# One sequence of drain and tiles per engine, one-hot tile tables, and first-layer statistics and bias sums at step ends

## The chip, the cores and the metric

The kernel runs on one core of a Trainium2 chip. Its engines are TensorE (PE, matrix products into PSUM), VectorE (DVE), ScalarE (ACT), GpSimd (POOL) and SyncE (SP, DMA issue); each works through its own queue in order, and semaphores tie the queues together. The metric is the time of one execution in device microseconds (us), lower is better. Before the change it is 266.42, the median of three runs.

## The reference, cut to what matters

Sixteen blocks of 128 rows of 128 numbers (x) go through cross-attention with eight heads against a context of the same shape, then through a mixture of sixteen experts in which every row uses its three best. Both have a residual, all is float32.

```python
def reference(x, ctx, Wq, Wk, Wv, Wo, bo, gate, W1, b1, W2, b2):
    q, k, v = heads(layernorm(x) @ Wq), heads(ctx @ Wk), heads(ctx @ Wv)
    x = x + merge(softmax(q @ k.T * 64 ** -0.5) @ v) @ Wo + bo
    h = layernorm(x)
    p = softmax(h @ gate)                       # 16 experts
    w = p on its 3 largest, divided by their sum
    y_e = relu(h @ W1[e] + b1[e]) @ W2[e] + b2[e]
    return x + sum over e of w[e] * y_e
```

## The kernel before

All of it is one function, `xattn_moe`, with a program for each engine, written out by hand; the order of the work is the order of the code. `pipeline(step)` runs step i for i = 0 to 18. In step i, PE computes the scores of block i (`s_ps`, L1176), the value product of block i-1 (`oT_ps`, L1187), the projections of block i+1 (L1068, L1083), transposes the second norm of block i-2 (L1196), its gate logits (L1204), the output projection of block i-1 (`o_ps`, L1216), a running count of rows per expert for block i-3 (`count`, L1096), and the transpositions of block i's probabilities (L1090). DVE takes the row maxima of the scores (`smax`, L717), multiplies the probabilities by their inverse sums in two halves (L998), adds the residual (`x1`, L941), takes its statistics up to the variance (`ve2`, L970) and chooses experts and slots. POOL raises the variance to the power -1/2 (`rstd`, L533). ACT does the exponentials (L600) and copies PSUM to SBUF.

**The first norm.** The statistics of x (`stats1`, L699 to L706) come in five groups of 1, 3, 4, 4 and 4 blocks. DVE does all five ahead of step 0. POOL raises each group's variances (L491) and then adds `bo` to x for all blocks (`xbo`, L502), sets zeros for fillings (L509), and goes on to the steps.

**Lists.** For every block, POOL scatters the normalised rows, with gate weight and destination, into one list per expert in HBM: three indirect DMAs a block (`list_k`, L517), the last ones in steps 16 to 18. Between them POOL takes `rstd` of the last block, and ahead of the last block's three it writes the fillings (L564) that pad each list to whole tiles of 128 rows.

**Tiles.** The lists are cut into 64 tiles. The tile step s transposes tile s (`xT_ps`), does the second layer of tile s-4 (`y_ps`), the first layer of tile s-1 (`h_ps`) and transposes the hidden values of tile s-2 on PE; DVE adds the biases (`hid`, `y_sb`), ACT copies, applies the relu and the gate weight (`yg`), and POOL scatters the rows to `results` (L573). Which expert a tile belongs to stands in a table: engines read it into registers (TENSOR_LOAD) to address the weights. There are two tables. `table_a` holds the first 16 tiles, which are full after eleven blocks; it is worked out on DVE in steps 13 to 15 by running sums and comparisons. `table` holds the rest and is worked out on DVE after step 18. The first 16 tiles run as `early_step`, four to six of them inside steps 16 to 18, with one PSUM bank each for `xT`, `hT` and `y`. The other 48 run in a hardware loop of 16 tile steps a turn, with two banks each, 16 buffers `xt`, and one TENSOR_LOAD of 20 values a turn on PE, on DVE and on SP:

```python
            with eng.Fori(1, TURNS) as turn:
                steps(turn, UNROLL * turn + EARLY, range(UNROLL))
```

At the end SP and ACT wait for all scatters, load the results back in eight pieces, DVE adds them, and SP writes the output.

Of the kernel before, what the change touches and what calls it, by code (L numbers as in the profile page):

```python
# [10 lines left out]
F32 = mybir.dt.float32  # L11
# [7 lines left out]
P = 128  # L19
# [4 lines left out]
def xattn_moe(nc, x, ctx_in, wq, wk, wv, wo, bo, gate, w1, b1, w2, b2, out):  # L24
# [9 lines left out]
    NG = len(STARTS) - 1  # L34

# [12 lines left out]
    UNROLL = 16  # L48
    TILES = -(-TILES_MAX // UNROLL) * UNROLL
    TURNS = TILES // UNROLL - 1  # L50

    EARLY = UNROLL
    SURE = 11
    assert (SURE * N * TOP_K - E * (P - 1)) // P >= EARLY and TILES_MIN > EARLY

    PER = 16 // UNROLL

# [9 lines left out]
    assert TILES <= P and H == 2 * P and E == B  # L67
# [5 lines left out]
    with ExitStack() as ctx:  # L73
# [10 lines left out]
        x_sb = sb("x_sb", [P, B, D])  # L84
        xbo = sb("xbo", [P, B, D])
        x1 = sb("x1", [P, B, D])
        wq_sb = sb("wq_sb", [P, HID])
        wk_sb = sb("wk_sb", [P, HID])
        wv_sb = sb("wv_sb", [P, HID])
# [4 lines left out]
        neg_half = sb("neg_half", [P, GRP])  # L94

# [28 lines left out]
        tile_row = sb("tile_row", [P, 1])  # L124
# [17 lines left out]
        filled = sb("filled", [P, E], I32)  # L142
        tiles_i = sb("tiles_i", [P, E], I32)
        tiles_f = sb("tiles_f", [P, E])
        ones_f = sb("ones_f", [P, E])
        ends = sb("ends", [P, E])
        passed = sb("passed", [P, E])
        starts = sb("starts", [P, E])
        entry = sb("entry", [P, 2])
        t_start = sb("t_start", [P, 1])  # L150
        t_expert = sb("t_expert", [P, 1])

        table = sb("table", [1, 2, LAG2 + P + UNROLL], I32)
        earlier_p = sb("earlier_p", [P, E, P // PART], BF16)
# [3 lines left out]
        full_ends = sb("full_ends", [P, E])  # L158
        full_passed = sb("full_passed", [P, E])
        full_starts = sb("full_starts", [P, E])  # L160
        full_expert = sb("full_expert", [P, 1])
        full_start = sb("full_start", [P, 1])
        full_off = sb("full_off", [P, 1])
        full_entry = sb("full_entry", [P, 2])
        table_a = sb("table_a", [1, 2, LAG2 + EARLY], I32)
        clipped = sb("clipped", [P, E + 1])
        taken = sb("taken", [P, E + 1])
        next_base = sb("next_base", [P, E])
        row_base = sb("row_base", [P, 1])
        left = sb("left", [P, E])  # L170
        step_of = sb("step_of", [P, E])
# [4 lines left out]
        bufs = range(UNROLL)  # L176
        xt = [sb(f"xt{j}", [P, ROW]) for j in bufs]
# [18 lines left out]
        xn2T = [sb(f"xn2T{p}", [P, N]) for p in two]  # L196

# [10 lines left out]
        xT_ps = [t_ps, o_ps]  # L208
        h_ps = [q_ps[:, 0:HS, :].rearrange("p c n -> p (c n)"), k_ps[:, 0:HS, :].rearrange("p c n -> p (c n)")]
        hT_ps = [v_ps[:, 0:H].rearrange("p (c n) -> p c n", c=HS), oT_ps[:, 0:HS, :]]  # L210
        y_ps = [s_ps[0][:, 0, :], s_ps[1][:, 0, :]]

        xT_early = oT_ps[:, 0, :]
        hT_early = s_ps[1][:, 0:HS, :]
        y_early = s_ps[0][:, 0, :]
# [81 lines left out]
        tab_step = sem("tab_step")  # L297
        filled_done = sem("filled_done")
# [1004 lines left out]
```

## Time and profile before

| | us |
|---|---|
| median of 3 runs | 266.42 (266.2 to 267.15) |
| the profiled execution | 266.11 |
| its span, first to last instruction | 264.3 |

| stretch of the span, us | what runs |
|---|---|
| 0 to 10 | loads, first projections |
| 10 to 45 | scores of block 0 to scores of block 4 |
| 45 to 128 | steps 4 to 14 |
| 128 to 161.5 | step 15, drain of the last blocks, first tiles |
| 161.5 to 246.4 | tiles, up to the end of the last scatter |
| 246.4 to 264.3 | results back, sums, output |

Over the span PE is busy 221.1 us (84%), DVE 177.7, ACT 161.8 and POOL 145.3. These shares are averages over stretches with different limits, so the profile is read stretch by stretch: which engine is idle there, and what ended its wait. In a row of the timeline, the first number is the start, the second the duration, and the bracket the idle time of that engine just before with what ended it. Busy time of PE counts its products as pipelined, and POOL's rows are rough.

### The profile page before, as it was taken

To read this page: it belongs to the slowest core of one execution; us is meant where nothing else is said; L and a number is where in the kernel's file an instruction comes from. 1 tells how busy PE (TensorE), PEld (TensorE's weight loads), DVE (VectorE), ACT (ScalarE), POOL (GpSimd) and SP (SyncE) were. 2 spreads that over 40 slices of the span, in tenths; PEclk is the share of its full clock that TensorE was granted. 3 is DMA by queue.
4 is the path that set the end of the run, shared out by engine and by line. 5 is a ranking of instruction groups with operands and counts; after the bars stand their busy time and mean duration, and the time that the engine had idled before them with its cause. 6 is when DMAs were issued, how large, how long until landed. Compare 5 with 4: busy or idle time off the path is not lost.

```text
span 264.3 us, 6213 instructions
## 1 busy us (share of the span) xinstructions
PE 221.1 (84%) x1773; PEld 186.6 (71%) x1774; DVE 177.7 (67%) x689; ACT 161.8 (61%) x610; POOL 145.3 (55%) x180
## 2 busy tenths in 40 slices
PE   7929999999999999999778578969989998996000
PEld 7718788888888888888566467848879987994000
DVE  1784778988888889889994375534545554563086
ACT  2363899888888898888841235644666675664000
POOL 2399000455566655555456547775776776777200
PEclk9986999999999999999955589997999999999655
DMA  7802498222222211501016214433343443311395
GB/s 217 231 0 53 120 368 258 56 80 74 82 82 80 81 45 54 156 23 34 30 50 158 55 54 182 109 104 90 84 121 86 102 117 82 89 50 55 113 380 170
DMA packets 32014, 28.91 MB, mean 109 GB/s; under 512 B 4208, under 2 KB 29424, under 8 KB 31600
## 3 DMA queue, kind: packets, MB, share of 16 engines
q1 hardware_dynamic: 24816, 17.12, 23.6%
q0 software_dynamic: 3728, 8.46, 9.5%
q10 hardware_dynamic: 3440, 2.97, 3.5%
q8 instruction: 14, 0.23, 0.4%
q14 instruction: 16, 0.13, 0.2%
HBM read 17.97 MB, written 10.57 MB: 108 GB/s over the span
## 4 chain that ended last, share of the span: by engine, by line
PE 71%; DVE 14%; DMA 4%; issue 4%; ACT 3%; POOL 1%; DVEq 1%; SPq 1%; POOLq 0%; ACTq 0%
PE s_ps L1109 8%; PE s_ps L1176 7%; PE oT_ps L1187 6%; PE o_ps L1216 6%; PE q_ps L1068 5%; PE k_ps L1068 4%; PE v_ps L1083 4%; PE q_ps L1116 4%; PE k_ps L1116 4%; DVE x L1051 4%; PE s_ps L1138 4%; PE k_ps L1090 3%; PE q_ps L1090 2%; PE v_ps L1121 2%; PE oT_ps L1121 2%
## 5 line engine op out<-in xcount | busy, mean ns | idle before, releaser
L517 POOL DMA_INDIRECT lists<-xrow,slot x48 | 54.5, 1136 | 43.9 <-DVE xrow L745 33.7
L573 POOL DMA_INDIRECT results<-yg,xt x64 | 61.3, 958 | 23.6 <-issue 16.2
L600 ACT ACTIVATE prob<-s_ps,nmax 128x128 f32<-128x128 f32 x128 | 45.4, 372 | 15.1 <-DVE nmax L721 15.1
L614 ACT ACTIVATE yg<-y_sb,xt 128x128 f32<-128x128 f32 x48 | 19.3, 402 | 20.8 <-DVE y_sb L771 20.4
L1109 PE MATMUL s_ps<-w_sb,hidT 128*128 x192 | 29.7, 277 | 1.5 <-ACT hidT L617 1.5
L771 DVE TENSOR_TENSOR y_sb<-s_ps,b_sb 128x128 f32<-128x128 f32 x48 | 14.0, 292 | 22.3 <-PE s_ps L1109 22.1
L717 DVE TENSOR_REDUCE smax<-s_ps 128x4 f32<-128x512 f32 x32 | 22.3, 696 | 9.4 <-PE s_ps L1176 9.4
L600 ACT ACTIVATION_READ_ACCUMULATOR prob<-s_ps,nmax 128x1 f32 x128 | 26.8, 209 | 0.0
L1109 PEld LDWEIGHTS s_ps<-w_sb,hidT 128*128 128x128 f32 x192 | 25.2, 191 | 2.2 <-issue 2.2
L998 DVE TENSOR_TENSOR prob<-prob,rsum 128x512 f32<-128x512 f32 x32 | 23.6, 738 | 1.1
L533 POOL TENSOR_TENSOR rstd<-ve,neg_half 128x1 f32<-128x1 f32 x16 | 9.2, 574 | 21.2 <-DVE ve L970 20.9
L1176 PE MATMUL s_ps<-kT,qT 64*128 64x128 f32 x256 | 19.5, 294 | 0.0
L1216 PE MATMUL o_ps<-wo_sb,oT 128*128 128x128 f32 x128 | 19.1, 294 | 0.0
L1068 PE MATMUL q_ps<-xcT,wq_sb 128*128 128x128 f32 x128 | 18.5, 288 | 0.4 <-ACT xcT L684 0.4
L1187 PE MATMUL oT_ps<-probT,v 128*64 128x128 f32 x256 | 18.6, 290 | 0.0
L1176 PEld LDWEIGHTS s_ps<-kT,qT 64*128 64x128 f32 x256 | 16.3, 196 | 2.8 <-issue 2.8
L1068 PEld LDWEIGHTS q_ps<-xcT,wq_sb 128*128 128x128 f32 x128 | 15.5, 191 | 3.2 <-issue 3.1
L1068 PE MATMUL k_ps<-xcT,wk_sb 128*128 128x128 f32 x128 | 17.6, 282 | 0.0
L1068 PEld LDWEIGHTS k_ps<-xcT,wk_sb 128*128 128x128 f32 x128 | 17.0, 206 | 0.0
L1216 PEld LDWEIGHTS o_ps<-wo_sb,oT 128*128 128x128 f32 x128 | 16.4, 201 | 0.1
L1083 PE MATMUL v_ps<-wv_sb,xcT 128*128 128x512 f32 x32 | 16.4, 594 | 0.0
L1187 PEld LDWEIGHTS oT_ps<-probT,v 128*64 128x64 f32 x256 | 14.6, 144 | 1.9 <-issue 0.2
(178 smaller groups left out, 536.4 us busy)
## 6 DMA issues: line engine op xcount, KB each, us to landing
xt<-lists SPq DMA_DIRECT2D x64, 65.0 KB, 1.9
w_sb<-in_L_ffn_W SPq DMA_DIRECT2D x32, 128.0 KB, 2.6
b_sb<-in_L_ffn_b SPq DMA_DIRECT2D x1, 2048.0 KB, 8.3
prod_sb<-results SPq DMA_DIRECT2D x4, 384.0 KB, 6.6
prod_sb<-results ACTq DMA_DIRECT2D x4, 384.0 KB, 7.6
lists<-filling ACTq DMA_DIRECT2D x1, 1040.0 KB, 11.0
b_sb<-in_L_ffn_b SPq DMA_DIRECT2D x1, 1024.0 KB, 12.1
results<-yg,xt POOLq DMA_INDIRECT x64, 2.2
```

The source lines that it names most:

```text
L517: pool.indirect_dma_start(lists, bass.IndirectOffsetOnAxis(ap=slot[b % 2][:, k:k + 1], axis=0), xrow[b % ROWS][:, k, :], None).then_inc(li ...
L573: pool.indirect_dma_start(results, bass.IndirectOffsetOnAxis(ap=xt[j][:, DEST:DEST + 1].bitcast(I32), axis=0), yg[j][:, :], None).then_inc ...
L600: last = nc.scalar.activation(prob[p][:, g, c, :], s_ps[g][:, c, :], ACT.Exp, bias=nmax[p][:, g, c:c + 1], scale=SCALE, accum_out=psum_row ...
L717: nc.vector.tensor_reduce(smax[p][:, g, :], s_ps[g][:, :, :], AX_X, ALU.max).then_inc(smax_done, 1)
L998: nc.vector.tensor_tensor(prob[p][:, g, :, :], prob[p][:, g, :, :], rsum[p][:, g, :, None].to_broadcast([P, HC, N]), ALU.mult).then_inc(re ...
L1068: last = nc.tensor.matmul(to[:, c, :], w[:, c * P:(c + 1) * P], xcT[p][:, which, :], start=True, stop=True)
L1083: nc.tensor.matmul(v_ps[:, :], xcT[p][:, 1, :], wv_sb[:, :], start=True, stop=True).then_inc(t_v, 1)
L1109: last = nc.tensor.matmul(y_ps[k], hidT[k][:, c, :], w2_sb[:, bass.ds(expert(LAG2), 1), c, :].rearrange("p a d -> p (a d)"), start=(c == 0 ...
L1116: nc.tensor.matmul(h_ps[k], xtT[k][:, :], w1_sb[:, bass.ds(expert(LAG1), 1), :].rearrange("p a h -> p (a h)"), start=True, stop=True).then ...
L1176: last = nc.tensor.matmul(s_ps[g][:, c, :], qT[p][rows, c, :], kT[p][rows, c, :], start=True, stop=True)
L1187: last = nc.tensor.matmul(oT_ps[g * DH:(g + 1) * DH, c, :], v[q][:, h], probT[q][:, g, c, :], start=True, stop=True)
L1216: last = nc.tensor.matmul(o_ps[:, P:P + D], oT[q][:, c, :], wo_sb[:, c, :], start=(c == 0), stop=(c == HC - 1))
```

## The change

It does two things together.

*The start.* Groups 2 to 4 of the statistics move from ahead of step 0 to the ends of steps 0, 1 and 2 (`stats1(i + 2)`), each followed on POOL by its `rstd1_of`. The bias sum moves from POOL to DVE, four blocks at the ends of steps 0 to 3 (`add_bias`). The fillings' zeros are set half by POOL between its first two `rstd1_of` and half by a copy on ACT.

*Drain and tiles.* `pipeline` runs 16 steps in place of 19. What steps 16 to 18 did, and all tile steps, stand after it as one written sequence on each engine; the loop is gone. There is one `tile_step(s)` for all tiles, of which there are now 63. PSUM banks become two for `xT` and `hT` from tile 6 on and for `y` from tile 10 on. Each tile has its own `xt` buffer, so SP no longer waits for a scatter before it loads a tile; these buffers lie over arrays of the first half (x, its weights, probabilities). PE and DVE read their registers for four tiles at a time (`GROUP`), SP for sixteen. The tables are worked out with one-hot rows: for pairs of expert and index of a tile, minimum, maximum and sums give the step of each pair, a comparison with the step numbers gives a one-hot row, and small matrix products turn these into rows of the one `table`, for the first 16 tiles in step 14, for the rest after tile steps 7 to 10.

The diff, cut to its core:

```diff
-    TILES = -(-TILES_MAX // UNROLL) * UNROLL
+    TILES = TILES_MAX
+    GROUP = 4
...
+        TWO_XT, TWO_HT, TWO_Y = 6, 6, 10
...
-            for i in range(B + 3):
+            for i in range(B):
                 step(i, i % 2)
...
@@ SP
-                sp.wait_ge(y_out[j], PER * (s - j))
-                sp.dma_start(xt[j][:, :], lists[bass.ds(row(0), P), :]).then_inc(xt_in[j], 16)
+                sp.wait_ge(xt_in[s % BUFS], 16 * (s // BUFS))
+                load_tile(s)
@@ POOL
+            rstd1_of(0)
+            nc.gpsimd.memset(filling[:, 0:HALF, 0:DEST], 0.0).then_inc(filling_ready, 1)
+            rstd1_of(1)
...
-                nc.gpsimd.tensor_tensor(xbo[:, grp(g), :], x_sb[:, grp(g), :],
-                                        bo_sb[:, None, :].to_broadcast([P, STARTS[g + 1] - STARTS[g], D]), ALU.add).then_inc(xbo_ready, 1)
-            nc.gpsimd.memset(filling[:, :, 0:DEST], 0.0).then_inc(filling_ready, 1)
...
+            scatter(0)
+            scatter(1)
+            pool.wait_ge(fill_at_ready, 1)
...
@@ ACT
+            nc.scalar.copy(filling[:, HALF:E + IDLE, 0:DEST], zero[:, :, None].to_broadcast([P, E + IDLE - HALF, DEST])).then_inc(filling_ready, 1)
...
@@ DVE
-            for g in range(2, NG):
-                stats1(g)
             pipeline(step)
...
+                if i < NG - 2:
+                    stats1(i + 2)
+                if i < B // GRP:
+                    add_bias(i * GRP, (i + 1) * GRP)
...
+                if is_tile(s) and s % GROUP == 0:
+                    bias_rows(s)
...
-            after(nc.vector.tensor_tensor_scan(ends[:, :], ones_f[:, :], left[:, :], 0.0, ALU.mult, ALU.add))
-            after(nc.vector.tensor_scalar(passed[:, :], ends[:, :], tile_f[:, :], None, ALU.is_le))
...
+            for c in range(3):
+                nc.vector.tensor_scalar(tile_hot[:, c, :], step_f[:, EARLY:TILES], tile_at[:, c, 0:1], tile_valid[:, c:c + 1],
+                                        ALU.is_equal, ALU.mult).then_inc(hot_ready, 1)
...
@@ PE
+                    if s % GROUP == 0:
+                        load_rows(pe, rows, 1, s, GROUP, E - 1)
...
+            tile_step(0)
+            weigh_values(B - 1)
+            transpose_xn2(B - 2)
+            count(B - 3, v_ps[:, 0:E])
+            tile_step(1)
+            gate_logits(B - 2)
+            project_out(B - 1)
+            tile_step(2)
+            tile_step(3)
+            count(B - 2, v_ps[:, 0:E])
+            tile_step(4)
+            transpose_xn2(B - 1)
...
+            for s in range(EARLY, TILES + LAG2):
+                tile_step(s)
```

DVE, from the last statistics ahead of step 0 to the first maxima of step 1, before (a number behind a name is the buffer; `s_ps0` and `s_ps1` are the two halves of the scores):

```order
L699 BN_STATS bn1<-x_sb 128x6 x4
L703 BN_AGGR mv1<-bn1 128x2 x4
L706 TENSOR_SCALAR ve1<-mv1 128x4
L717 TENSOR_REDUCE smax0<-s_ps0 128x4
L721 TENSOR_SCALAR nmax0<-smax0 128x4
L717 TENSOR_REDUCE smax0<-s_ps1 128x4
L721 TENSOR_SCALAR nmax0<-smax0 128x4
L996 RECIPROCAL rsum0<-psum_row0 128x4
L998 TENSOR_TENSOR prob0<-prob0,rsum0 128x512
```

The same place on DVE now, from the maxima of step 0's second half on:

```order
L744 TENSOR_REDUCE smax0<-s_ps1 128x4
L748 TENSOR_SCALAR nmax0<-smax0 128x4
L1017 RECIPROCAL rsum0<-psum_row0 128x4
L1019 TENSOR_TENSOR prob0<-prob0,rsum0 128x512
L738 TENSOR_SCALAR xn10<-x_sb,mv1,rstd1 128x128
L1017 RECIPROCAL rsum0<-psum_row0 128x4
L1019 TENSOR_TENSOR prob0<-prob0,rsum0 128x512
L718 BN_STATS bn1<-x_sb 128x6 x4
L722 BN_AGGR mv1<-bn1 128x2 x4
L725 TENSOR_SCALAR ve1<-mv1 128x4
L730 TENSOR_TENSOR xbo<-x_sb,bo_sb 128x512
L744 TENSOR_REDUCE smax1<-s_ps0 128x4
```

The statistics group moved behind step 0's second probability multiplication, and the bias sum of four blocks came in behind it.

PE, from the transpositions of block 15's probabilities to its output projection, before (`prob1`, `v1` and `oT1` are block 15's; `xn20` is the second norm of block 14; `xt0` is tile 0):

```order
L1090 MATMUL k_ps<-ident,prob1 128x128 x4
L1096 MATMUL v_ps<-mask1,before 128x16
L1097 MATMUL v_ps<-earlier1,ones 128x16
L1187 MATMUL oT_ps<-probT1,v1 64x128 x8
L1196 MATMUL t_ps<-ident,xn20 128x128
L1204 MATMUL o_ps<-gate_sb,xn2T0 128x16
L1216 MATMUL o_ps<-wo_sb,oT1 128x128 x4
L368 TENSOR_LOAD table_a
L1131 MATMUL oT_ps<-ident,xt0 128x128
```

PE at the same place now:

```order
L1151 MATMUL k_ps<-ident,prob1 128x128 x4
L371 TENSOR_LOAD table
L1207 MATMUL s_ps1<-ident,xt0 128x128
L1177 MATMUL oT_ps<-probT1,v1 64x128 x8
L1185 MATMUL t_ps<-ident,xn20 128x128
L1157 MATMUL v_ps<-mask1,before 128x16
L1158 MATMUL v_ps<-earlier1,ones 128x16
L1207 MATMUL s_ps1<-ident,xt1 128x128
L1221 ISA
L1221 MATMUL q_ps<-w1_sb,xtT0 128x256
L1189 MATMUL o_ps<-gate_sb,xn2T0 128x16
L1194 MATMUL o_ps<-wo_sb,oT1 128x128 x4
```

The table load and tile 0 moved ahead of the value product, the count behind it, and tile 1 with the first layer of tile 0 ahead of the output projection.

POOL, from the lists of block 14 on, before (with the semaphores that each row waits for):

```order
L517 DMA lists<-xrow,slot 36864x130 [waits slot_ready,gates_ready,xrow_ready,dest_ready]
L517 DMA lists<-xrow,slot 36864x130 x2
L538 COPY xrow<-dest_i 128x3 [waits listed0]
L564 DMA lists<-filling,fill_at 36864x130 [waits fill_at_ready]
L517 DMA lists<-xrow,slot 36864x130 [waits slot_ready,gates_ready,xrow_ready,dest_ready]
L517 DMA lists<-xrow,slot 36864x130 x2
L573 DMA results<-yg,xt 10240x128 [waits yg_ready] x64
```

POOL at the same place now:

```order
L524 DMA lists<-xrow,slot 36736x130 [waits slot_ready,gates_ready,xrow_ready,dest_ready]
L524 DMA lists<-xrow,slot 36736x130 x2
L545 COPY xrow<-dest_i 128x3 [waits listed0]
L565 DMA results<-yg,xt 10112x128 [waits yg_ready] x2
L586 DMA lists<-filling,fill_at 36736x130 [waits fill_at_ready]
L524 DMA lists<-xrow,slot 36736x130 [waits slot_ready,gates_ready,xrow_ready,dest_ready]
L524 DMA lists<-xrow,slot 36736x130 x2
L565 DMA results<-yg,xt 10112x128 [waits yg_ready] x61
```

Two scatters moved ahead of the fillings and the last lists, and there is one scatter fewer.

## Rows read from the trace of the kernel before

**Rows 1.** Timeline of PE: start, duration, line, operation, out<-in, count.

```profile
10.18 1.16 PE L1176 MATMUL s_ps<-kT,qT 64*128 64x128 f32 x16
...
30.31 1.16 PE L1176 MATMUL s_ps<-kT,qT 64*128 64x128 f32 x16
...
45.24 1.16 PE L1176 MATMUL s_ps<-kT,qT 64*128 64x128 f32 x16
```

**Rows 2.** Timeline of DVE, the first steps; brackets give idle time before.

```profile
9.67 0.87 DVE L699 BATCH_NORM_STATS2 bn<-x_sb 128x6 f32<-128x128 f32 x4
...
13.84 0.68 DVE L717 TENSOR_REDUCE smax<-s_ps 128x4 f32<-128x512 f32 x1
...
16.52 1.23 DVE L998 TENSOR_TENSOR prob<-prob,rsum 128x512 f32<-128x512 f32 x1
...
19.08 1.57 DVE L998 TENSOR_TENSOR prob<-prob,rsum 128x512 f32<-128x512 f32 x1
...
31.52 0.69 DVE L717 TENSOR_REDUCE smax<-s_ps 128x4 f32<-128x512 f32 x1 [0.37 <-PE s_ps L1176]
...
35.80 0.69 DVE L998 TENSOR_TENSOR prob<-prob,rsum 128x512 f32<-128x512 f32 x1
...
37.91 0.15 DVE L970 TENSOR_SCALAR ve<-mv 128x1 f32<-128x1 f32 x1
```

**Rows 3.** Timeline of POOL, the first steps.

```profile
12.62 1.01 POOL L491 TENSOR_TENSOR rstd<-ve,neg_half 128x4 f32<-128x4 f32 x1 [0.38 <-DVE ve L706]
...
15.79 5.99 POOL L502 TENSOR_TENSOR xbo<-x_sb,bo_sb 128x128 f32<-128x128 f32 x5
```

**Rows 4.** Stretches: length, busy time of PE, PEld, DVE, ACT, POOL; PEclk, DMA.

```profile
128.00:161.50 33.50, 24.53 (x154) 19.29 (x154) 22.13 (x117) 12.95 (x53) 18.77 (x25) 0.69 0.32 95
```

**Rows 5.** Timeline of POOL, drain and tiles.

```profile
144.58 0.57 POOL L533 TENSOR_TENSOR rstd<-ve,neg_half 128x1 f32<-128x1 f32 x1 [0.95 <-DVE ve L970]
...
150.13 0.97 POOL L517 DMA_INDIRECT lists<-xrow,slot  x1 [2.29 <-DVE xrow L745]
...
156.71 0.97 POOL L564 DMA_INDIRECT lists<-filling,fill_at  x1 [2.88 <-DVE fill_at L935]
...
161.78 0.96 POOL L573 DMA_INDIRECT results<-yg,xt  x1 [0.30 <-issue]
...
183.86 0.96 POOL L573 DMA_INDIRECT results<-yg,xt  x1 [2.18 <-ACT yg L614]
...
199.99 0.96 POOL L573 DMA_INDIRECT results<-yg,xt  x1 [1.27 <-ACT yg L614]
...
221.21 0.96 POOL L573 DMA_INDIRECT results<-yg,xt  x1 [1.33 <-ACT yg L614]
...
245.48 0.96 POOL L573 DMA_INDIRECT results<-yg,xt  x1 [0.30 <-issue]
```

**Rows 6.** Timeline of PE, drain and tiles.

```profile
151.67 0.45 PE L1131 MATMUL oT_ps<-ident,xt 128*128 128x128 f32 x1
...
153.98 0.27 PE L1131 MATMUL oT_ps<-ident,xt 128*128 128x128 f32 x1
...
155.98 0.18 PE L1210 MATMUL o_ps<-ones,earlier_p 128*128 128x1 bf16 x1 [0.48 <-DVE earlier_p L990]
...
184.41 0.27 PE L1102 MATMUL t_ps<-ident,xt 128*128 128x128 f32 x1
...
185.62 0.27 PE L1102 MATMUL o_ps<-ident,xt 128*128 128x128 f32 x1
...
197.74 0.32 PE L1102 MATMUL t_ps<-ident,xt 128*128 128x128 f32 x1 [1.08 <-issue]
```

**Rows 7.** Timeline of DVE, block 15's residual in the drain.

```profile
144.34 0.15 DVE L970 TENSOR_SCALAR ve<-mv 128x1 f32<-128x1 f32 x1
...
144.88 0.17 DVE L759 TENSOR_TENSOR earlier<-earlier,mask 128x16 bf16<-128x16 bf16 x1
```

**Rows 8.** One line's instructions, 192 to 202 us: duration ns (min, median, max), start.

```profile
L348 PEldq TENSOR_LOAD <-table x1: 1516/1516/1516, 196.1 to 196.1; - x1
```

More of the change, by code:

```diff
@@ L576, in _ @@
+            scatter(0)
+            scatter(1)
+            pool.wait_ge(fill_at_ready, 1)
+            pool.indirect_dma_start(lists, bass.IndirectOffsetOnAxis(ap=fill_at[:, :], axis=0),
+                                    filling[:, 0:PART, :].rearrange("p r c -> p (r c)"), None).then_inc(filled_in, 16)
+            lists_of(B - 1)
+            for s in range(2, TILES):
+                scatter(s)
         @block.scalar
@@ L920, in step @@
                     dve.wait_ge(t_lg, i - 1)
[L921 removed]
+                    if live(i - 3):
                         dve.wait_ge(t_pre, i - 2)
@@ new lines, in scores, with weigh_values @@
+            def scores(b):
+                pe.wait_ge(qT_ready, b + 1)
+                pe.wait_ge(kT_ready, b + 1)
+                for c in range(HC):
+                    for g in two:
+                        part = slice(g * DH, (g + 1) * DH)
+                        last = nc.tensor.matmul(s_ps[g][:, c, :], qT[b % 2][part, c, :], kT[b % 2][part, c, :],
+                                                start=True, stop=True)
+                last.then_inc(t_s, 1)
+            def weigh_values(b):
+                pe.wait_ge(v_ready, b + 1)
+                pe.wait_ge(pTA_ready, b + 1)
+                pe.wait_ge(pTB_ready, b + 1)
+                for c in range(HC):
+                    for g in two:
+                        h = slice((2 * c + g) * DH, (2 * c + g + 1) * DH)
+                        last = nc.tensor.matmul(oT_ps[g * DH:(g + 1) * DH, c, :], v[b % 2][:, h], probT[b % 2][:, g, c, :],
+                                                start=True, stop=True)
+                last.then_inc(t_o, 1)
@@ new lines, in transpose_xn2, with gate_logits, project_out @@
+            def transpose_xn2(b):
+                pe.wait_ge(xn2_ready, b + 1)
+                if live(b + 3):
+                    pe.wait_ge(xcT_ready, b + 4)
+                nc.tensor.transpose(t_ps[:, 0:N], xn2[b % 2][:, :], ident[:, :]).then_inc(t_x2, 1)
+            def gate_logits(b):
+                pe.wait_ge(xn2T_ready, b + 1)
+                nc.tensor.matmul(o_ps[:, 0:E], xn2T[b % 2][:, :], gate_sb[:, :], start=True, stop=True).then_inc(t_lg, 1)
+            def project_out(b):
+                pe.wait_ge(oT_ready, b + 1)
+                for c in range(HC):
+                    last = nc.tensor.matmul(o_ps[:, P:P + D], oT[b % 2][:, c, :], wo_sb[:, c, :],
+                                            start=(c == 0), stop=(c == HC - 1))
+                last.then_inc(t_wo, 1)
@@ L1233, in step @@
[L1233 to L1241 removed]
+                    nc.tensor.matmul(o_ps[:, 2 * E:3 * E], ones[:, :], earlier[SURE % 2][:, :], start=True, stop=True).then_inc(t_full, 1)
```

931 lines of the change are left out of this document (456 added, 475 removed).

## The prediction

> **What bounds the kernel now.** Stages first (busy time and granted clock by stretch), then each stage's timeline, engine by engine. The steps of the sixteen blocks fill the stretch to about 128 us, the drain of the last blocks with the first tiles the stretch to 161.5, then come tiles alone, then the last sums. The reader should look at who is idle, and on whom.
>
> In the start, PE finishes the first scores soon after 10.18, but DVE reads them (smax) only at 13.84, because three groups of statistics, from 9.67 on, stand ahead of it [rows 1, 2]. After that DVE's two multiplications of the probabilities take 1.23 and 1.57 us where the same instruction takes 0.69 later on [rows 2]; GpSimd (POOL) adds the bias to x at that time, for 5.99 us [rows 3].
>
> In the drain the chain runs over all engines, and PE's mean granted clock there is 0.69, a mix of its two levels, 1.2 and 2.4 GHz [rows 4]. What matters most is POOL: each scatter of rows takes 0.96 and the next starts 0.30 after it, so 1.26 in a line, while a tile takes PE 1.21 at the full clock (two transpositions of xt, 184.41 and 185.62) [rows 5, 6]. From about 144.5 POOL holds the last chain: rstd of block 15, the lists of blocks 13 to 15, the fillings, and 64 scatters up to 246.44. In it POOL waits 2.29, 2.88, 2.18, 1.27 and 1.33 us [rows 5]. So **the end is POOL's work plus its waits**, counted from the variance ve of block 15, done at 144.49 [rows 7]. From the last scatter to the end of the span it is 264.3 - 246.44 = 17.9 us that the change does not touch.
>
> **The start.** The change takes the last three groups of statistics from in front of smax of step 0, and the bias sum from POOL to DVE; both now stand at step ends. In an undisturbed step, smax starts 1.21 after the scores (30.31 to 31.52), the second multiplication of the probabilities is done 4.97 after smax (35.80 + 0.69), and the step's last instruction, ve, 6.54 after it (37.91 + 0.15) [rows 1, 2]. A group of statistics costs (13.84 - 9.67) / 3 = 1.39; a bias sum of four blocks has 512 elements and two inputs like a probability multiplication, so 0.69. One such end-piece is 2.08. DVE's chain becomes: smax(0) at 10.18 + 1.21 = 11.39; step 0, which has no residual yet, is 4.97 + 2.08 = 7.05; steps 1 and 2 are 6.54 + 2.08 = 8.62 each; from smax(3) to the scores of step 4 it is 4.97 and about 0.5 for PE's last four transpositions. Sum 11.39 + 7.05 + 17.24 + 5.47 = 41.15. Those scores start now at 45.24 [rows 1], so **the gain is 4.1**. Steps 1 to 3 pay DVE's debts: 8.6 against the 7.5 of a step that PE bounds (30.31 to 45.24 is two steps). The fourth bias sum ends step 3, and by then DVE is level with PE. The halves of the zero filling, one on ScalarE (ACT), run where ACT and POOL wait for the first norms: nothing. If that cover were gone, the whole memset would cost what it does now beside DVE, some tenths.
>
> A rule of the Trainium skill speaks against this step. The rows first: POOL's rstd of a group takes 1.01 [rows 3], and in the new order it runs just when the bias sum starts. A tensor_tensor of DVE during POOL's small rstd at 144.58 (the row at 144.88) kept its usual 0.17 [rows 5, 7]. The Trainium skill, page "SBUF — State Buffer", section "Who interferes with whom", says that a DVE instruction with two SBUF inputs contends with a GpSimd instruction that reads SBUF, and that one waits out the other. By that rule each of three bias sums could wait up to 1.01, which is a rival below; the trace agrees for the big sum of 5.99 and not for the small rstd.
>
> **Steps 5 to 14.** A dozen small DVE instructions of 0.1 to 0.2 build the pair tables at step ends, where DVE is idle before the next scores; nothing. In step 14 some five more than before come ahead of the last probabilities: +0.5, given back in step 15, whose entries, clipping and PE wait for the count in mid-step go.
>
> **The drain.** The tiles start before block 15's value product instead of after its residual. What is worth time is whether POOL's line starts earlier and whether its waits go. First its start, ve(15): ahead of it stand now a table load and a tile transposition ahead of the value product, one transposition and one first-layer product ahead of the output projection, and hid of tile 1, which waits for one more such pair, ahead of stats2. A tile step at the low clock is 2.31 (151.67 to 153.98), at the high one 1.21 [rows 6]; such a pair is about half. Two pairs: 1.2 to 2.3. Against them stand the count in front of the value product and its wait, about 1.0 to 1.2. So ve(15) comes 0 to 2 later; I take **1.1 later**, from the middle.
>
> Then the line itself. After rstd(15) POOL has two lists, three of block 14, scatters of tiles 0 and 1, fillings, three lists of block 15, 61 scatters. Tile 0 and the fillings' addresses are due some 8 and 10 us after ve(15), when PE has run four and more tile steps, so nothing in it should wait. The five waits lose what exceeds the 0.30 of a line: 9.95 - 1.50 = 8.45. There are 63 tiles in place of 64: 1.26. Together **9.7**. The end of the last scatter moves from 246.44 by 9.7 - 1.1 = 8.6 to 237.8 (start not counted).
>
> PE must keep up. Its last count is at 155.98 [rows 6]; xn2 of block 15 no longer stands behind DVE's table load, which gives up to 2; I take 155. From there 60 tile steps of 1.21 are 72.6, and 2 bring the last product through DVE and ACT to POOL: 229.6, plus the register loads. The loop's load of 20 values per 16 tiles becomes one of 4 values per 4 tiles, 14 of them from there, on PE and at the same places on DVE. The load of 20 took 1516 ns and PE stood idle 1.08, so 0.44 of it was covered [rows 6, 8]. No row shows 4 values: by values alone 0.30, as a fixed cost 1.516. PE then idles 0 to 1.08 each time. I take the middle, 0.9, so 0.46: 14 x 0.46 = 6.4, and PE is done at 236.0, before POOL. DVE's load starts later but DVE has over 0.4 per tile to spare.
> The Trainium skill, page "DMA: Bandwidth & Descriptors", section "Latency and other measured facts", gives a floor of about 600 ns for a tensor_load. By it PE would idle about 0.16 each time and be done at 232; no run here shows it, and the sum stays POOL's.
>
> **Sum.** The profiled execution took 266.11 (span 264.3): 266.11 - 4.1 - 8.6 = 253.4. The median of the runs is 266.42, 0.3 more, so 253.7.
>
> **Rivals.** *PE becomes the bound* because a load of 4 costs what one of 20 does: 229.6 + 14 x 1.08 = 244.7, 6.9 after POOL: 260.6. For it: one instruction, no row that shows a share per value. Against it: no row of the trace.
> *The drain's chain does not shorten:* PE stays at the low clock, and tile work, loads included, pushes ve(15) by 4 in place of 1.1: 256.6. For it: 0.69 in this stretch [rows 4].
> *The start gives nothing like 4.1,* because the bias sums wait for POOL's rstd: 3 x 1.01 on the chain: 256.7. For it: the 1.23 and 1.57; against it: the 0.17 at 144.88. This is what the rule of "SBUF — State Buffer" in the Trainium skill would give.
> *Slower:* the clock. If the stop at each group of four takes PE to the low level for half of the 60 tile steps, they cost 30 x (2.31 - 1.21) = 33; PE ends at 269.0, 31.2 after POOL: 285. It turns slower from (237.8 - 236.0 + 12.7) / 1.10 = 13 such steps on. For it: the clock did fall where PE waited several times running, in the drain. Against it: the stop of 1.08 at 197.74 left the steps behind it at 1.21.
>
> **Chances.** Forecast 253.7 (250 to 256 on its own): 0.60. PE bound by loads: 0.12, half of it under 259.5. Drain not shorter: 0.10. Start spent: 0.09. Better than 250, with the high clock back early and ve(15) earlier: 0.04. Slower: 0.05. The range 250 to 259.5 leaves out half of the second, the better case and the slower one, 0.15. Faster by over 0.5% (about what a measurement of this kernel can tell from no change): 0.93; within: 0.02, where several rivals meet; slower: 0.05.
>
> **What would show it.** Start: smax at about 11.4, the two multiplications at 0.69, the scores of step 4 at 41.2. Drain: ve(15) about 1.1 later than now less the start's 4.1, so 141.5; POOL in a line at 1.26 from there to its last scatter near 233.7, no wait over 1 us. Tiles: PE idle about 0.46 ahead of every fourth transposition. Wrong, if POOL waits for ACT's yg in the tile stage (then PE bounds), if table loads take 1.4, if smax of steps 2 and 3 comes later than 1.5 after its scores' end, or if the granted clock falls in the tile stage.

## The result and the profile after

The changed kernel takes 252.27 us (median of four runs, 251.01 to 253.17) against 266.33 beside it: a ratio of 0.946 with a 95% interval of 0.941 to 0.951. The forecast was 253.7 with a range of 250.0 to 259.5. The profiled execution is the longest of the four, 253.17 with a span of 251.4.

The page of the changed kernel: busy times, the granted clock in 40 slices, the chain by engine, and POOL's group of scatters (the rows of the scatters: count, busy time, mean ns of one, idle time before). Last comes the clock's row of the kernel before.

```profile
span 251.4 us, 6047 instructions
PE 209.2 (83%) x1777; PEld 178.7 (71%) x1777; DVE 176.1 (70%) x688; ACT 161.7 (64%) x608; POOL 140.0 (56%) x184
PEclk9999999999999999999997999999999999985555
PE 60%; DVE 17%; DMA 6%; POOL 6%; issue 4%; ACT 4%; SPq 1%; POOLq 0%; DVEq 0%
L565 POOL DMA_INDIRECT results<-yg,xt x63 | 60.4, 958 | 19.1 <-issue 13.7
```

```profile
PEclk9986999999999999999955589997999999999655
```

Where the drain held the clock at 5 for three slices before, one slice of 7 is left. The chain by engine gives PE the most, so it hides what bounds the end; that is in POOL's timeline.

**Start.** The scores of steps 0, 2, 3 and 4 on PE (they answer to [rows 1]), then DVE ([rows 2]), both as timelines.

```profile
10.95 1.16 PE L1166 MATMUL s_ps<-kT,qT 64*128 64x128 f32 x16
...
24.60 1.16 PE L1166 MATMUL s_ps<-kT,qT 64*128 64x128 f32 x16
...
33.00 1.16 PE L1166 MATMUL s_ps<-kT,qT 64*128 64x128 f32 x16
...
41.34 1.16 PE L1166 MATMUL s_ps<-kT,qT 64*128 64x128 f32 x16
```

```profile
7.96 0.68 DVE L718 BATCH_NORM_STATS2 bn<-x_sb 128x6 f32<-128x128 f32 x3 [1.78 <-DMA x_sb<-in_x]
...
12.16 0.69 DVE L744 TENSOR_REDUCE smax<-s_ps 128x4 f32<-128x512 f32 x1 [1.63 <-PE s_ps L1166]
...
14.84 0.69 DVE L1019 TENSOR_TENSOR prob<-prob,rsum 128x512 f32<-128x512 f32 x1
...
16.23 0.69 DVE L1019 TENSOR_TENSOR prob<-prob,rsum 128x512 f32<-128x512 f32 x1
...
18.23 0.68 DVE L730 TENSOR_TENSOR xbo<-x_sb,bo_sb 128x512 f32<-128x512 f32 x1
18.87 0.69 DVE L744 TENSOR_REDUCE smax<-s_ps 128x4 f32<-128x512 f32 x1
```

Both multiplications are at 0.69, the sum at 0.68, and the scores of step 4 start at 41.34 where they started at 45.24: 3.9 earlier. The first maxima come at 12.16 because the scores start at 10.95 in this execution: the second part of x landed late, and DVE waited 1.78 for it.

**Drain and tiles.** POOL's timeline, the line that answers to [rows 5].

```profile
133.80 0.97 POOL L524 DMA_INDIRECT lists<-xrow,slot  x1 [0.28 <-POOL xrow L545]
134.80 0.57 POOL L540 TENSOR_TENSOR rstd<-ve,neg_half 128x1 f32<-128x1 f32 x1
...
138.42 0.97 POOL L524 DMA_INDIRECT lists<-xrow,slot  x1 [0.28 <-POOL xrow L545]
141.76 0.57 POOL L540 TENSOR_TENSOR rstd<-ve,neg_half 128x1 f32<-128x1 f32 x1 [2.36 <-DVE ve L926]
142.52 1.04 POOL L524 DMA_INDIRECT lists<-xrow,slot  x1 [0.20 <-issue]
...
149.17 0.98 POOL L565 DMA_INDIRECT results<-yg,xt  x1 [0.16 <-DVE slot L770]
...
151.72 0.96 POOL L586 DMA_INDIRECT lists<-filling,fill_at  x1 [0.30 <-issue]
...
232.54 0.96 POOL L565 DMA_INDIRECT results<-yg,xt  x1 [0.31 <-issue]
```

After rstd of block 15 at 141.76 no gap of POOL exceeds 0.31: the five waits of [rows 5] are gone. The last scatter ends at 233.50, and 17.9 later the span ends, as before. PE, by contrast, stands still for block 14's normalised rows (`xn`, made by DVE). Their variance is there at 133.17, but POOL's rstd stands behind the list that starts at 133.80 and begins at 134.80. DVE, then PE:

```profile
135.41 0.35 DVE L885 TENSOR_SCALAR xn<-x,mv,rstd 128x128 f32<-128x128 f32 x1 [1.68 <-POOL rstd L540]
```

```profile
132.70 1.09 PE L1177 MATMUL oT_ps<-probT,v 128*64 128x128 f32 x16 [0.40 <-ACT probT L668]
135.81 0.47 PE L1185 MATMUL t_ps<-ident,xn 128*128 128x128 f32 x1 [2.02 <-DVE xn L885]
...
137.57 1.83 PE L1194 MATMUL o_ps<-wo_sb,oT 128*128 128x128 f32 x8
139.23 0.27 PE L1207 MATMUL s_ps<-ident,xt 128*128 128x128 f32 x1
```

Behind the stop of 2.02 the transposition takes 0.47 where one at the full clock takes 0.27 to 0.33, and the output projection 1.83 where another execution, below, has 1.14.

The register loads, with duration in ns (minimum, median, maximum), of 4 values on PE and DVE and of 16 on SP (the last load of each has one value less):

```profile
L371 PEldq TENSOR_LOAD <-table x16: 329/332/931, 131.4 to 214.3; - x16
L371 DVEq TENSOR_LOAD <-table x16: 339/346/760, 133.6 to 215.1; - x16
L371 SPq TENSOR_LOAD <-table x4: 982/1086/1426, 126.5 to 178.5; - x4
```

PE's idle time put down to them, ahead of all 63 tile transpositions, is 0.3 in one place. And PE is far ahead of POOL at the end: ACT's last gated rows are done at 223.47 (the row's start and duration), while the scatter that sends them starts at 232.54.

```profile
223.07 0.40 ACT L630 ACTIVATE yg<-y_sb,xt 128x128 f32<-128x128 f32 x1 [0.70 <-DVE y_sb L806]
```

### The profile page after: what moved, and what is told of

The parts are those of the page before. It is cut to its first block, busy times and chain, and to the rows that moved or that the text cites. A ratio compares the mean times of both kernels' runs of the same rounds, so it can differ in the third digit from the quotient of the medians.

```text
span 251.4 us, 6047 instructions
## 1 busy us (share of the span) xinstructions
PE 209.2 (83%) x1777; PEld 178.7 (71%) x1777; DVE 176.1 (70%) x688; ACT 161.7 (64%) x608; POOL 140.0 (56%) x184
## 4 chain that ended last, share of the span: by engine, by line
PE 60%; DVE 17%; DMA 6%; POOL 6%; issue 4%; ACT 4%; SPq 1%; POOLq 0%; DVEq 0%
PE s_ps L1166 6%; PE o_ps L1194 5%; PE s_ps L1214 5%; PE q_ps L1221 5%; PE o_ps L1214 5%; PE q_ps L1129 4%; PE k_ps L1221 4%; PE oT_ps L1177 4%; PE k_ps L1129 4%; DVE x L1112 4%; PE v_ps L1144 4%; ACT prob L616 3%; POOL results L565 3%; DVE smax L744 2%; PE v_ps L1230 2%
## 5 line engine op out<-in xcount | busy, mean ns | idle before, releaser
L630 ACT ACTIVATE yg<-y_sb,xt 128x128 f32<-128x128 f32 x63 | 25.3, 402 | 28.5 <-DVE y_sb L806 28.1
L1214 PE MATMUL s_ps<-w_sb,hidT 128*128 x144 | 22.6, 279 | 0.7 <-DVE y_sb L806 0.5
L1019 DVE TENSOR_TENSOR prob<-prob,rsum 128x512 f32<-128x512 f32 x32 | 22.1, 692 | 1.1
L1112 DVE TENSOR_TENSOR x<-x,prod_sb 128x256 f32<-128x256 f32 x24 | 9.6, 423 | 16.6 <-DMA prod_sb<-results 16.0
L1214 PEld LDWEIGHTS s_ps<-w_sb,hidT 128*128 128x128 f32 x144 | 19.0, 192 | 1.7 <-issue 1.3
L1221 PE MATMUL q_ps<-w_sb,xtT 128*128 x64 | 19.6, 390 | 0.0
L1221 PE MATMUL k_ps<-w_sb,xtT 128*128 x62 | 18.5, 381 | 0.0
L806 DVE TENSOR_TENSOR y_sb<-s_ps,b_sb 128x128 f32<-128x128 f32 x36 | 10.5, 291 | 11.3 <-PE s_ps L1214 10.4
L1177 PE MATMUL oT_ps<-probT,v 128*64 128x128 f32 x256 | 17.5, 279 | 0.4 <-ACT probT L668 0.4
L1214 PE MATMUL o_ps<-w_sb,hidT 128*128 x108 | 16.8, 279 | 0.4 <-ACT hidT L633 0.4
```

Of the source, the lines that this page charges most:

```text
L630: nc.scalar.activation(yg[k % BUFS][:, :], y_sb[k % 2][:, :], ACT.Copy, scale=xt[k][:, GATE:GATE + 1]).then_inc(yg_ready, 1)
L1019: nc.vector.tensor_tensor(prob[p][:, g, :, :], prob[p][:, g, :, :], rsum[p][:, g, :, None].to_broadcast([P, HC, N]), ALU.mult).then_inc(re ...
L1177: last = nc.tensor.matmul(oT_ps[g * DH:(g + 1) * DH, c, :], v[b % 2][:, h], probT[b % 2][:, g, c, :], start=True, stop=True)
L1214: last = nc.tensor.matmul(y_ps(k), hidT[k % 2][:, c, :], w2_sb[:, bass.ds(rows[k], 1), c, :].rearrange("p a d -> p (a d)"), start=(c == 0) ...
L1221: nc.tensor.matmul(h_ps[k % 2], xtT[k % 2][:, :], w1_sb[:, bass.ds(rows[k], 1), :].rearrange("p a h -> p (a h)"), start=True, stop=True).t ...
```

## The experiments

Times are medians; runs of one group shared a chip and the runs of the kernel before (266.1 to 266.6).

### The changed kernel again

No edit.

> The changed kernel once more, as the base for the runs beside it: 252.3 by its first four runs (251.0 to 253.2). Theory A, the end is POOL's line: from rstd of block 15 to the end of the last scatter it takes 91.7 us again (141.76 to 233.50 in the first profile), whatever the total, and a difference between executions lies ahead of that rstd. Theory B, the tile stage itself varies (PE, the clock, the landing of tiles): the 91.7 changes by as much as the total does, up to 2 us.

Measured: 252.23 (250.94 to 253.38), ratio 0.948 (0.943 to 0.953). This profile is of a short execution (span 249.2). POOL's rstd of block 15 and its last scatter:

```profile
139.55 0.57 POOL L540 TENSOR_TENSOR rstd<-ve,neg_half 128x1 f32<-128x1 f32 x1 [0.99 <-DVE ve L926]
...
230.36 0.96 POOL L565 DMA_INDIRECT results<-yg,xt  x1 [0.30 <-issue]
```

From the one's start to the other's end it is 91.77, in the first profile 91.74. So the tile stage takes the same time in both, and the 2.2 between the two spans lies ahead of that rstd: 0.72 in the scores of step 0 (10.23 and 10.95, with the landing of x), the rest in the drain. The stretches there (length, busy time of PE, PEld, DVE, ACT and POOL with counts, then the granted clock, DMA share and GB/s), first execution, then second:

```profile
132.00:136.00 4.00, 1.58 (x18) 1.18 (x19) 2.18 (x14) 1.32 (x5) 3.20 (x6) 0.95 0.74 171
136.00:140.00 4.00, 4.00 (x22) 3.65 (x21) 2.09 (x11) 0.80 (x3) 2.80 (x4) 0.62 0.38 102
```

```profile
132.00:136.00 4.00, 1.93 (x24) 1.56 (x24) 2.18 (x12) 1.04 (x5) 3.37 (x5) 1.00 0.81 181
136.00:140.00 4.00, 3.16 (x24) 2.42 (x22) 3.31 (x21) 1.77 (x7) 2.58 (x4) 1.00 0.33 84
```

PE in the second execution:

```profile
135.12 0.33 PE L1185 MATMUL t_ps<-ident,xn 128*128 128x128 f32 x1 [2.07 <-DVE xn L885]
...
136.06 1.14 PE L1194 MATMUL o_ps<-wo_sb,oT 128*128 128x128 f32 x8
```

The same stop of PE, 2.07 and 2.02, left the clock at 2.4 GHz in the second execution and was followed by 1.2 GHz in the first. Theory A holds.

### Each half alone

`drain_only`: the changed kernel with the old start. `start_only`: the kernel before with the new start.

On DVE, `drain_only` against the changed kernel, then `start_only` against the kernel before (POOL and ACT follow):

```diff
-                if i < NG - 2:
-                    stats1(i + 2)
-                if i < B // GRP:
-                    add_bias(i * GRP, (i + 1) * GRP)
...
+            for g in range(2, NG):
+                stats1(g)
             pipeline(step)
```

```diff
+                if i < NG - 2:
+                    stats1(i + 2)
+                if i < B // GRP:
+                    add_bias(i * GRP, (i + 1) * GRP)
...
-            for g in range(2, NG):
-                stats1(g)
             pipeline(step)
```

> The changed kernel with the start as it was before (three groups of statistics ahead of step 0, the bias sum and all zeros on POOL). Theory A, the start is worth what its chain says: the scores of step 4 come 3.9 later (45.2 in place of 41.34), steps 4 to 14 give 0 to 0.8 of it back because their end pieces are the same, so 255.4 to 256.2. Rival, the start's gain is lost again further on, since POOL's line or PE sets the pace anyway: 252.3 to 253.5.

> The kernel before with the new start alone. Theory A, start and drain are independent: smax of step 0 near 12, scores of step 4 near 41.3, end 3.9 earlier than 266.3, so 262.4, and with the other half alone the two gains add up to the whole of 14.1. Rival, the old drain with its waits for DVE and PE gives part back: 263.5 to 266. Second rival, the bias sums contend with POOL's rstd: three of 1 us each, 265.5.

Measured: drain alone 256.86, ratio 0.965 (0.961 to 0.970); start alone 262.13, ratio 0.984 (0.978 to 0.989). Against the 266.11 beside them that is 9.25 and 3.98, together 13.2 of the 13.9 that both give, within the intervals. DVE's multiplications with the old start (tiles and pipeline new), then the scores of step 4 with only the start new:

```profile
15.98 1.23 DVE L1017 TENSOR_TENSOR prob<-prob,rsum 128x512 f32<-128x512 f32 x1
...
18.54 1.57 DVE L1017 TENSOR_TENSOR prob<-prob,rsum 128x512 f32<-128x512 f32 x1
```

```profile
41.17 1.16 PE L1189 MATMUL s_ps<-kT,qT 64*128 64x128 f32 x16
```

The 1.23 and 1.57 return, to the digit, with the old start, in which POOL's big sum runs from 15.26 to 21.25. With the old start the scores of step 4 come at 44.62, in the changed kernel of the same group at 40.61: 4.0. Theory A in both: within the intervals the two halves are independent. The many edits of the drain (buffers, banks, the written tile steps, the tables, the order of the scatters) were not run apart, so which of them took away which wait is not shown.

### What bounds the tiles

`pe_extra` gives PE 47 more transpositions. `omit4` and `omit12` leave out the scatters of 4 and 12 tiles, so that their results are missing; copies of x, written to `results` in step 5, stand in their place.

```diff
+                    if s >= EARLY:
+                        nc.tensor.transpose(xT_ps(s), xt[s][:, 0:D], ident[:, :])
                     nc.tensor.transpose(xT_ps(s), xt[s][:, 0:D], ident[:, :]).then_inc(m_xT, 1)
```

```diff
             for s in range(2, TILES):
-                scatter(s)
+                if not 48 <= s < 52:
+                    scatter(s)
```

`omit12` has 60 for 52; the waits for the scatters ahead of the last loads are shortened by as many.

> The changed kernel with every transposition of xt from tile 16 on done twice into the same bank: 47 more PE instructions of 0.11. Theory A, POOL's scatters at 1.26 set the pace and PE runs ahead of them (the last gated rows are ready at 223.47, their scatter starts at 232.54 in the changed kernel's profile): the 5.2 go into those 9.07, no change, 252.2. Rival, PE sets the pace of the tiles, as the prediction's first rival had it: 257.4.

> The changed kernel without the scatters of tiles 48 to 51 (their rows of the results stay as preset by three copies of x in step 5; all other work is done). Theory A, POOL's line sets the end: four pitches of 1.26 less, 247.2. Rival, PE or the chain behind it sets the end: 252.2, or 251 where only the queue's last wait moves.

> The changed kernel without the scatters of tiles 48 to 59 (their rows stay as preset by copies of x; all other work is done). Without four the end came 5.1 earlier (247.08). Theory A, PE and ACT take over once POOL has given up its lag: the last gated rows are ready at 223.47 in the changed kernel's profile and their scatter starts at 232.54, so 9.07 can go and no more, 243.2, and POOL waits for ACT before tile 60 or 61. Rival, POOL alone sets the end down to there: twelve pitches of 1.26, 237.1.

Measured: 252.26, 247.08 and 244.05, against 252.2 for the changed kernel. The extra PE work (5.2 by its own estimate) costs nothing: the last gated rows come at 226.41, and their scatter still starts 4.5 later, at 230.91. Four scatters fewer are worth 5.1, four pitches of 1.26; twelve are worth 8.2 and not 15.1. With twelve left out POOL waits for ACT at tile 60:

```profile
222.17 0.96 POOL L569 DMA_INDIRECT results<-yg,xt  x1 [7.75 <-ACT yg L636]
...
224.69 0.96 POOL L569 DMA_INDIRECT results<-yg,xt  x1 [0.31 <-issue]
```

So POOL sets the end, and PE would from about 8 us less on. My 243.2 for the last was 0.9 too short: I let the last scatter start with its own rows, at 223.47, but it stands behind two others that could not start before 222.17, and starts at 224.69.

### What a register load costs

```diff
-    GROUP = 4
+    GROUP = 16
```

> The changed kernel with registers read for 16 tiles at a time on PE and DVE, four loads of 15 or 16 values in place of sixteen of 3 or 4. Theory A, a load costs by its values (0.33 for 4 on PE, 1.0 to 1.4 for 16 on SP): each load of 16 takes 1.0 to 1.4, PE stops for some 0.5 to 1.0 three times, and the end does not move, since POOL sets it: 252.2. Rival by the prediction's middle, a load has a fixed part of 0.6 or more: loads of 16 then take about 1.0 but the sixteen small ones together 5 us less of PE, and if PE set the pace the end would come up to 4 earlier.

Measured: 252.51, ratio 0.947 (0.942 to 0.952): no change. The loads on PE, and its longest stop for one:

```profile
L371 PEldq TENSOR_LOAD <-table x4: 1252/1286/1702, 130.0 to 199.8; - x4
```

```profile
201.59 0.30 PE L1207 MATMUL t_ps<-ident,xt 128*128 128x128 f32 x1 [0.95 <-issue]
```

332 ns for 4 values, 1286 for 16: (1286 - 332) / 12 = 80 ns a value, and 332 - 4 x 80 = 12 is all that a straight line through these two leaves as a fixed part. It is not quite straight: for the 20 values of the kernel before the line gives 1.61 us, and 1.42 (median of four) was measured. Either way a load costs by its size. PE stops 0.51, 0.53 and 0.95 for three of these loads, while for small ones it stops 0.3 in all, and the end doesn't move. The Trainium skill, page "DMA: Bandwidth & Descriptors", section "Latency and other measured facts", has a floor of about 600 ns for a tensor_load; the 329 measured here for a load of 4 values lie below it, and the measurement decides.

### Bias sum and rstd side by side

```diff
-                if i < NG - 2:
-                    stats1(i + 2)
                 if i < B // GRP:
                     add_bias(i * GRP, (i + 1) * GRP)
+                if i < NG - 2:
+                    stats1(i + 2)
```

> The changed kernel with the bias sum ahead of the statistics at the ends of steps 0 to 2, so that no POOL rstd of a group runs beside a bias sum. In the changed kernel those rstd took 1.38 to 1.40 beside a sum of 0.68, and 1.01 before the change. Theory A, POOL's instruction is the one held, for the 0.4 to 0.5 that they overlap, and its result is not yet due: rstd of a group falls to about 1.0, the sum stays at 0.68, the total at 252.2. Rival, DVE's chain pays for the overlap: the scores of step 4 and the end come 0.4 to 1.2 earlier.

Measured: 252.39, ratio 0.945 (0.940 to 0.951): no change. From the scores of step 0 to those of step 4 it takes 30.39, as in the changed kernel. POOL's rows, in the changed kernel, then here:

```profile
18.41 1.40 POOL L486 TENSOR_TENSOR rstd<-ve,neg_half 128x4 f32<-128x4 f32 x1 [6.32 <-DVE ve L725]
24.65 0.56 POOL L540 TENSOR_TENSOR rstd<-ve,neg_half 128x1 f32<-128x1 f32 x1 [4.85 <-DVE ve L926]
```

```profile
18.21 1.03 POOL L486 TENSOR_TENSOR rstd<-ve,neg_half 128x4 f32<-128x4 f32 x1 [6.92 <-DVE ve L725]
23.85 0.94 POOL L540 TENSOR_TENSOR rstd<-ve,neg_half 128x1 f32<-128x1 f32 x1 [4.61 <-DVE ve L926]
```

Whichever rstd runs beside the sum is 0.37 or 0.38 longer (1.40 for 1.03, where the sum ran from 18.23 to 18.91; 0.94 for 0.56, where it ran from 23.68 to 24.36), and DVE's sum keeps 0.68. The sum overlaps either rstd by about 0.5 and starts 0.17 or 0.18 ahead of it. The Trainium skill, page "SBUF — State Buffer", section "Who interferes with whom", says that the order of issue decides which of the two is blocked. The trace agrees: the sum starts first and keeps its 0.68, and POOL pays 0.37 or 0.38, off the path. The prediction's rival had the sides the wrong way round. The new order was meant to leave no rstd of a group beside a sum; it moves the overlap to the rstd of a block. Theory A holds in that DVE's chain does not pay.

### POOL's order in the drain

Two moves on POOL, each alone and both, and then a finer order.

`rstd14_first` has the first edit, `lists13_first` the second, `both_first` both.

```diff
             dests(B - 4)
-            row_is_whole(B - 4)
-            list_k(B - 4, 0)
             rstd_of(B - 2)
-            list_k(B - 4, 1)
-            list_k(B - 4, 2)
+            lists_of(B - 4)
```

```diff
             dests(B - 3)
-            row_is_whole(B - 3)
-            list_k(B - 3, 0)
+            lists_of(B - 3)
             rstd_of(B - 1)
-            list_k(B - 3, 1)
-            list_k(B - 3, 2)
```

> The changed kernel with two moves on POOL: rstd of block 14 ahead of the first list of block 12 (now behind it, at 134.80, though its variance is there at 133.17), and all three lists of block 13 ahead of rstd of block 15 (two of them now behind it, while POOL idles 2.36 for that variance). Theory A, POOL's line from here sets the end: PE's wait of 2.02 and its half clock at 136 to 139 go, the variance of block 15 comes 1.3 earlier, and POOL's second list of block 13 starts at 139.7 in place of 142.52, less the 0.77 that rstd now takes behind it: 2.1 less, 250.2. Rival, PE or the tables set the end (fill addresses, slots of block 15 then come too late for POOL): 252 to 252.5.

> The changed kernel with only rstd of block 14 moved ahead of the first list of block 12. Theory A, PE's wait of 2.02 for the normalised rows of block 14 shrinks to 0.7 to 0.9, and with it goes the low clock at 136 to 139 that the changed kernel has in some executions: the variance of block 15 comes at 139.2 to 140.2 in place of 139.5 to 141.7, POOL idles about 1 for it as before, and the end is 251.0 with less spread. Rival, the clock falls anyway, for the stops ahead of it: 252.2 with the same spread.

> The changed kernel with only the three lists of block 13 moved ahead of rstd of block 15. Theory A, POOL's idle 0.99 to 2.36 ahead of that rstd is filled, whatever the clock does, but the rstd then comes up to 2.5 after its variance, PE stops for it, and POOL loses up to 0.5 at the slots of block 15: 250.5 to 251. Rival, that later rstd costs as much as the filling gains: 252.2.

Measured: both 250.01, ratio 0.939 (0.935 to 0.944); rstd of block 14 alone 250.31, 0.941 (0.937 to 0.945); the lists of block 13 alone 251.49, 0.943 (0.939 to 0.948), beside 252.2 and 0.948 (0.943 to 0.953) for the changed kernel. The first two intervals reach just into that of the changed kernel; the third overlaps it by half, so a gain by the lists alone is not shown. With rstd of block 14 earlier, PE's stop and POOL's rstd of block 15:

```profile
134.18 0.33 PE L1182 MATMUL t_ps<-ident,xn 128*128 128x128 f32 x1 [0.93 <-DVE xn L882]
```

```profile
138.74 0.57 POOL L540 TENSOR_TENSOR rstd<-ve,neg_half 128x1 f32<-128x1 f32 x1
```

PE's stop falls from 2.02 to 0.93, the granted clock stays at 1.00 through 128 to 144 in this profile, and POOL no longer waits for the variance of block 15 at all, where I had left it about 1: 250.3 in place of 251.0. The smaller spread that I expected did not come (249.94 to 252.10), and the earlier rstd does not keep the clock up by itself: with both moves the stop is 0.89, and the granted clock was 0.57 over 128 to 132. With only the lists moved, that rstd starts right behind its variance and not up to 2.5 after it, and POOL waits elsewhere, for that variance and, not foreseen, for the slots of block 14:

```profile
142.10 0.57 POOL L540 TENSOR_TENSOR rstd<-ve,neg_half 128x1 f32<-128x1 f32 x1 [0.81 <-DVE ve L923]
...
144.12 1.05 POOL L524 DMA_INDIRECT lists<-xrow,slot  x1 [1.31 <-DVE xrow L769]
```

With both, three lists make rstd of block 15 late, PE stops again, and POOL waits 0.79 in all for block 15's slots:

```profile
142.90 0.48 PE L1179 MATMUL t_ps<-ident,xn 128*128 128x128 f32 x1 [1.71 <-DVE xn L879]
```

```profile
151.14 0.96 POOL L524 DMA_INDIRECT lists<-xrow,slot  x1 [0.79 <-DVE xrow L766]
```

So `pool_line` puts two lists ahead of that rstd and one behind it, and writes the destinations of four blocks earlier:

```diff
                 if live(i - 3) and i < B - 1:
                     dests(i - 3)
+                if is_step(i, B - 2):
+                    dests(B - 4)
+                    dests(B - 3)
...
-            dests(B - 4)
-            row_is_whole(B - 4)
-            list_k(B - 4, 0)
             rstd_of(B - 2)
-            list_k(B - 4, 1)
-            list_k(B - 4, 2)
-            dests(B - 3)
+            lists_of(B - 4)
             row_is_whole(B - 3)
             list_k(B - 3, 0)
+            list_k(B - 3, 1)
             rstd_of(B - 1)
-            list_k(B - 3, 1)
+            dests(B - 2)
+            dests(B - 1)
             list_k(B - 3, 2)
-            dests(B - 2)
             lists_of(B - 2)
-            dests(B - 1)
             scatter(0)
             scatter(1)
```

> The changed kernel with POOL's drain in this order: destinations of blocks 12 and 13 written in step 14, rstd of block 14 ahead of the lists of block 12, two lists of block 13, rstd of block 15 with the destinations of blocks 14 and 15 behind it, the third list of block 13, then as before. Where all three lists of block 13 stood ahead (250.01), rstd of block 15 ran 2.7 after its variance was there, PE stopped for 1.71 and fell to the low clock, and POOL then waited 0.49 too long for the slots of block 15. Theory A, POOL's line sets the end: rstd of block 15 comes 1.3 earlier than there, that wait and 0.2 to 0.3 of copies go, 249.3. Rival, what is left in the drain hangs on PE and DVE and not on POOL's order: 250.0.

Measured: 249.44 (249.22 to 250.28), ratio 0.936 (0.932 to 0.939), its interval below that of the changed kernel, 0.943 to 0.953: the fastest version here that does all the work, 2.8 under the change. POOL:

```profile
140.05 0.57 POOL L540 TENSOR_TENSOR rstd<-ve,neg_half 128x1 f32<-128x1 f32 x1
...
149.99 0.96 POOL L524 DMA_INDIRECT lists<-xrow,slot  x1 [0.30 <-issue]
```

rstd of block 15 comes 1.85 earlier than with all three lists ahead, and block 15's lists start without a wait. Theory A had 1.3 and 249.3. Its interval overlaps those of `both_first` and `rstd14_first`, and it moves destinations as well, so that two lists ahead are better than three or one is likely and not shown.

## Why the prediction came close, point by point

**The bound: right.** The end is POOL's work from rstd of block 15 on. Shown from both sides: PE work added costs nothing, and four scatters left out are worth 1.26 each.

**The start: right in sum, off in its pieces.** 4.1 was forecast; 3.9 at the scores of step 4, 4.0 between runs of one group, 3.98 for the start alone in time. smax of step 0 came at 12.16 in place of 11.39, with x's landing (11.44 in the second execution). The steps of 7.05, 8.62 and 8.62 were 6.71, 7.92 and 8.25 from maxima to maxima. Steps 0 and 1 wait 0.24 and 0.23 for ACT ahead of the second multiplication, where the step of [rows 2], from which 4.97 and 6.54 were taken, waits 0.43. And step 1 has no choice of experts yet: from its second multiplication to its variance it takes 0.93 in place of 6.54 - 4.97 = 1.57. The last piece was 6.30 in place of 5.47, as the scores of step 4 start 1.30 after the second multiplication and not 0.5. In all 29.2 for 29.8. The rival "start spent" is out: the sums kept 0.68, and smax of steps 2 and 3 came 1.03 and 0.88 after its scores' end, under the 1.5 named as a sign.

**Steps 5 to 14: a small miss.** From the scores of step 4 to those of step 15 it takes 83.47, before 82.71: 0.76 where I had 0.5, all of it in step 14 (8.28 for 7.53). That step 15 gives it back can't be told from the term that follows.

**The variance of block 15: close in size, its mechanism missed.** From the scores of step 15 to the end of this variance it took 16.54 before (127.95 to 144.49). The prediction adds 1.1 and takes back 0.5 in step 15, so 0.6 more. The first profile has 16.86 (124.81 to 141.67), 0.3 more, the second 15.41 (124.06 to 139.47), 1.1 less. The six other profiles that leave the order of the drain as it is (`drain_only`, `pe_extra`, `group16`, `bias_first`, `omit4`, `omit12`) have 16.23 to 17.61. So executions differ by more than the whole term, and no single one can size it.

What the step left out is PE's new wait for block 14's rstd behind a list on POOL. With that rstd earlier the same stretch takes 14.26 (`rstd14_first`), 15.14 (`both_first`) and 14.70 (`pool_line`): without the long wait the drain brings this variance 1.4 to 2.3 earlier than the kernel before, where the step had it later. At a granted clock of 1.00 the wait accounts for it: 2.07 less 0.93 is 1.14, and 15.41 less 14.26 is 1.15. The clock is the other part. The old drain ran at a granted 0.50 to 0.68 over 132 to 150 (0.69 over the whole stretch, [rows 4]); the new one at 0.95 and 0.62 over 132 to 140 in the first profile, and at 1.00 in the second. The first two profiles, with the same wait, are 1.45 apart in this stretch. So the work ahead of this variance was priced too high, or the clock that it runs at too low (these two are not told apart), and the wait was priced at nothing. That 141.67 met the forecast 141.5 comes from errors of opposite sign, and is partly luck.

**The line: right.** 9.7 was forecast; from the variance of block 15 to the end of the last scatter it took 101.95 and takes 91.83, so 10.1. Nothing in it waits, and the last scatter ends at 233.50, forecast near 233.7.

**PE behind POOL: right as an order, wrong in size.** Less the start's 4.1, the last rows were forecast for 231.9; they were ready at 223.47, 8.4 earlier. The term that failed is the load: 0.9 for 4 values, from the middle between 0.30 and 1.516; it is 0.33, near the lower bound, PE stops for almost none, and 6.4 go. The last count came at 147.31 in place of 150.9, another 3.6. From there to the last rows it takes 76.16 in place of 74.6, which gives 1.6 back: most of the first ten tile steps took 1.27 to 2.06 in place of 1.21. Why they did was not tested. The rival "PE bound by loads" rested on the upper bound and is out.

**The clock rival: out.** The granted clock is 1.00 over 160 to 195, with a load at every fourth tile.

## What to carry to other kernels

Find the queue that runs without a gap to the end, count its instructions, and ask where it starts and where it still waits; the engine with the largest share of the chain, here PE with 60%, may be nine microseconds ahead of it. A small instruction that another engine waits for belongs ahead of long transfers in the same queue, but not at the price of an idle queue: the best order here has two lists ahead of the rstd (249.4; 250.3 with one and 250.0 with three, both near enough to leave it open). Where a price lies between "by size" and "all fixed" and only one size is in the trace, carry both ends rather than the middle.

## What was not expected of the hardware

- A register load costs by its size: 0.33 us for 4 values, 1.29 for 16, 1.42 for 20 on PE (medians), so 80 ns a value up to 16 and almost no fixed part.
- The same stop of PE, 2.0 to 2.1, was followed by the low clock in one execution of the changed kernel and not in another; between the two profiles it goes with some 1.4 of the 2.2. Of the eight profiles with the changed drain only one stays at 1.00 over 128 to 144, of the three with the earlier rstd (stops of 0.89 to 0.93) also one. What decides is open.
- Beside a DVE sum that starts first it is POOL's small rstd that is held, by 0.37 or 0.38. Beside POOL's sum of x and bias, which started first, it was DVE: 1.23 and 1.57 for 0.69.
- A scatter of `results` on POOL keeps its 0.96 and the 0.30 behind it for 61 in a row, at a DMA share of 0.73 (170 to 175) as at 0.14 (195 to 200).
